# Settling the attention output chunk by chunk inside the pass of a graph network kernel

**Trace summary.** How to read it: one execution, slowest core, us unless ns; L and a number is a source line. 1 busy time by engine, 2 the same in 40 slices (tenths; PEclk the granted TensorE clock), 3 DMA queues, 4 the chain that set the end, 5 groups by cost and what they waited for, 6 DMA issues and landing times. The chain is left out here.

```text
span 2026.2 us, 43212 instructions
## 1 busy us (share of the span) xinstructions
PE 1706.1 (84%) x13175; PEld 1364.0 (67%) x13175; DVE 1445.0 (71%) x4926; ACT 991.8 (49%) x2598; POOL 976.4 (48%) x998
## 2 busy tenths in 40 slices
PE   6699889888883799999557999967589999299996
PEld 5588778777773567677554888856468888166664
DVE  4798889888886999996666666655766664744656
ACT  2466556555654666664305777631277775411000
POOL 3777777777773000000366777735677774300000
PEclk9899999999996899999658999976699999699998
DMA  6877668777760345553352111108221111344542
GB/s 188 228 211 230 202 203 237 203 221 219 207 197 13 108 170 182 200 172 150 119 135 62 46 42 42 47 14 214 57 66 43 42 42 36 123 163 185 196 163 88
DMA packets 145072, 276.88 MB, mean 137 GB/s; under 512 B 28295, under 2 KB 88333, under 8 KB 141556
## 3 DMA queue, kind: packets, MB, share of 16 engines
q1 hardware_dynamic: 105102, 191.71, 29.4%
q0 software_dynamic: 35456, 79.88, 14.8%
q10 hardware_dynamic: 4278, 2.42, 0.5%
HBM read 228.82 MB, written 45.08 MB: 135 GB/s over the span
## 5 line engine op out<-in xcount | busy, mean ns | idle before, releaser
L1023 POOL DMA_INDIRECT gated_rows<-p_tab,src_idx x416 | 430.4, 1035 | 142.9 <-issue 131.6
L1387 POOL DMA_INDIRECT ring<-table,src_idx x384 | 379.2, 988 | 150.1 <-issue 93.3
L2230 PE MATMUL bank<-counts,mean_xs 128*128 128x416 bf16 (+2 forms) x1350 | 219.3, 321 | 31.8 <-DVE mean_xs L1718 31.8
L1121 ACT ACTIVATE gated_sig<-gated_pre 128x512 f32<-128x512 f32 x208 | 131.2, 631 | 209.5 <-DVE gated_pre L1193 205.4
L1052 PE MATMUL bank<-gated_wide_q,gated_comb 128*128 128x256 f32 x832 | 218.1, 385 | 3.6 <-DMA gated_wide_q<-q_tab 3.6
L2230 PEld LDWEIGHTS bank<-counts,mean_xs 128*128 128x128 bf16 x1350 | 126.1, 97 | 115.9 <-issue 34.1
L1566 PEld LDWEIGHTS bank<-attention_counts,h_sb 128*128 128x128 f32 x900 | 157.5, 190 | 63.6 <-ACT attention_counts L1531 5.1
L1566 PE MATMUL bank<-attention_counts,h_sb 128*128 128x232 f32 (+1 forms) x900 | 191.9, 341 | 3.5 <-DVE attention_counts L1621 3.0
L1193 DVE TENSOR_TENSOR gated_pre<-bank,gated_rows 128x512 f32<-128x512 f32 x208 | 142.8, 686 | 70.8 <-PE bank L1052 34.0
L1555 PE MATMUL bank<-attention_wide_b,scratch 128*128 128x400 f32 x448 | 188.4, 502 | 0.0
L1501 ACT ACTIVATE scratch<-attention_plain,w_c 128x128 f32<-128x128 bf16 x448 | 153.5, 391 | 33.0 <-issue 22.7
(11 more groups left out here) (417 smaller groups left out, 3958.9 us busy)
## 6 DMA issues: line engine op xcount, KB each, us to landing
counts<-count_tabs SPq DMA_DIRECT2D x16, 2675.0 KB, 9.5
scratch<-in_edge_attr_dram SPq DMA_DIRECT2D x51, 512.0 KB, 3.9
count_tabs<-mean_counts SPq DMA_DIRECT2D x8, 2675.0 KB, 11.0
gated_relr<-rel_rows SPq DMA_DIRECT2D x104, 128.0 KB
gated_ids<-id_rows SPq DMA_DIRECT2D x26, 512.0 KB
gated_wide_q<-q_tab SPq DMA_DIRECT2D x208, 64.0 KB
attend_hot_lo<-low_hots SPq DMA_DIRECT2D x52, 256.0 KB, 3.7
gated_ea<-in_edge_attr_dram SPq DMA_DIRECT2D x51, 256.0 KB, 3.0
```

The lines of the kernel that those rows point to most:

```text
L1023: pool.indirect_dma_start(out=rows[:, q % TICKS, c, :], out_offset=None, in_=p_tab, in_offset=bass.IndirectOffsetOnAxis(ap=src_idx[:, b, j ...
L1121: act.activation(flat(sig[:, q % 4, :, :]), flat(pre[:, q % 2, :, :]), ACT.Sigmoid).then_inc(sig_ready, 1)
L1387: pool.indirect_dma_start(out=rows[:, n % RING, j, :], out_offset=None, in_=table, in_offset=bass.IndirectOffsetOnAxis(ap=src_idx[:, gathe ...
L2230: mm = pe.matmul(BANKS_D[q % ND][:, 0:width], xs[l][:, m // 3, m % 3, :], counts[:, s % 2, m // 3, at:at + width], start=(m == 0), stop=(m ...
```

**Starting point.**

- median of 3 runs: 2030.41 us (2030.04 to 2035.61)
- profiled execution: 2028.14 us, span 2026.2 us
- busy in the span: PE 84%, DVE 71%, ACT 49%, POOL 48%
- PE busy tenths, 40 slices of 50.65 us: 6699889888883799999557999967589999299996
- granted TensorE clock, tenths of full: 9899999999996899999658999976699999699998
- first attention pass, stage behind it: slices 22 to 27
- second attention pass, stage behind it: slices 29 to 35
- the two count tables loaded in the second stage: 2675 KB each, 13.1 us from issue to landing

**Computes.**

```python
def _gat_layer(x, src, dst, edge_attr, W, att_s, att_d, We, att_e, b):
    ...
    h = x @ W
    a_s = h @ att_s
    a_d = h @ att_d
    a_e = ea @ We @ att_e
    alpha = jax.nn.leaky_relu(a_s[src] + a_d[dst] + a_e, NEG_SLOPE)
    m = jax.ops.segment_max(alpha, dst, num_segments=n)
    ex = jnp.exp(alpha - m[dst])
    w = ex / jax.ops.segment_sum(ex, dst, num_segments=n)[dst]
    return jax.ops.segment_sum(w[:, None] * h[src], dst, num_segments=n) + b
h = _gat_layer(x, src, dst, edge_attr, W1, a1s, a1d, We1, ae1, b1)
h = jax.nn.relu(h)
return _gat_layer(h, src, dst, edge_attr, W2, a2s, a2d, We2, ae2, b2)
...
x = _layernorm(x + _L2_gnn_ref(x, edge_index, edge_attr_128, ...), axis=-1)
```

**Modification.** The seven chunks that the first seven blocks complete (tiles 0 to 19) are settled inside the pass: TensorE transposes a chunk at a fixed step, and in the steps behind it ACT scales it and DVE joins, adds bias and makes relu or residual, statistics and norm. The softmax shares are made in three parts of the node tiles, at steps 35, 57 and 76, from auxiliary rows whose gathers begin at gathered batch 12 (16 before). The gathered sums use one bank of PSUM, where they used two, and the other is for the transposes. In the stage behind the pass the last five tiles are left, in chunks of three and two. POOL does no part of it any more, and the norm is made by other instructions (bn_aggr, and the norm of every tile on DVE). The result is in y_sb, so that the stages behind read y_sb where they read cur or x_sb, and the one-hot tiles of the pass lie in cur.

```diff
+    SETTLED = CHUNK[0:LEAP]
+    UNSETTLED = [slice(DONE[LEAP - 1], DONE[LEAP - 1] + 3), slice(DONE[LEAP - 1] + 3, NT)]
+    BY_THIRD = [slice(0, DONE[2]), slice(DONE[2], DONE[5]), slice(DONE[5], NT)]
+    STEPS_A = NDW + A_BLOCKS[LAST - 1][1]
+    VEC_AT = {35: 0, 57: 1, 76: 2}
+    SETTLE_AT = {s: c for c, s in enumerate((37, 51, 65, 79, 90, 101, 108))}
+    assert len(SETTLE_AT) == LEAP and max(SETTLE_AT) + 7 < STEPS_A
+    assert all(s > ATP * (c + 2) + 2 for s, c in list(SETTLE_AT.items())[0:5])
...
+    def settle_parts(sb, sem, l, chunks, banks, both, bias):
+
+        first, n_chunks = chunks[0].start, len(chunks)
+        tiles = chunks[-1].stop - first
+        flipped, taken, shared, joined = sem("own_flipped"), sem("own_taken"), sem("own_shared"), sem("own_joined")
+        if l == 2:
+            stats, mean_var = sb("stats", [P, tiles, 6]), sb("mean_var", [P, tiles, 2])
+            var, root_, rstd, fix = [sb(n, [P, tiles]) for n in ("var", "root", "rstd", "fix")]
+            told, gathered, var_ready, root_ready, normed = [sem(f"own_{n}") for n in ("told", "gathered", "var_ready", "root_ready", "normed")]
+
+        def tiles_of(c):
+            return range(chunks[c].start, chunks[c].stop)
+
+        def upto(c, r):
+            return r * tiles + chunks[c].stop - first
+
+        def here(c):
+            return slice(chunks[c].start - first, chunks[c].stop - first)
+
+        def place(c, r):
+            return banks[(r * n_chunks + c) % len(banks)]
+
+        def flip(pe, c, r=0):
+            before = r * n_chunks + c - len(banks)
+            if before >= 0:
+                pe.wait_ge(taken, upto(before % n_chunks, before // n_chunks))
+            for i, t in enumerate(tiles_of(c)):
+                mm = pe.transpose(place(c, r)[:, i * P:(i + 1) * P], acc[:, t * P:(t + 1) * P], ident[:, :])
+            mm.then_inc(flipped, 1)
+
+        def scale(act, c, r=0):
+            act.wait_ge(flipped, r * n_chunks + c + 1)
+            for i, t in enumerate(tiles_of(c)):
+                act.activation(y_sb[:, t, :], place(c, r)[:, i * P:(i + 1) * P], ACT.Copy, scale=both[:, 0, t:t + 1]).then_inc(taken, 1)
+
+        def share_own(dve, c, r=0):
+            dve.wait_ge(taken, upto(c, r))
+            for t in tiles_of(c):
+                dve.scalar_tensor_tensor(out=y_sb[:, t, :], in0=h_sb[:, t, :], scalar=both[:, 1, t:t + 1],
+                                         in1=y_sb[:, t, :], op0=ALU.mult, op1=ALU.add).then_inc(shared, 1)
+
+        def join_own(dve, c, r=0):
+            k, before = chunks[c], 2 * (r * n_chunks + c)
+            dve.wait_ge(shared, upto(c, r))
+            dve.tensor_tensor(y_sb[:, k, :], y_sb[:, k, :], over(bias[:, :], k.stop - k.start), ALU.add).then_inc(joined, 1)
+            dve.wait_ge(joined, before + 1)
+            if l == 1:
+                dve.tensor_scalar(y_sb[:, k, :], y_sb[:, k, :], 0.0, None, ALU.max).then_inc(joined, 1)
+            else:
+                dve.tensor_tensor(y_sb[:, k, :], y_sb[:, k, :], x_sb[:, k, :], ALU.add).then_inc(joined, 1)
+
+        def measure_own(dve, c, r=0):
+            k = here(c)
+            dve.wait_ge(joined, 2 * (r * n_chunks + c) + 2)
+            for t in tiles_of(c):
+                dve.bn_stats(stats[:, t - first, :], y_sb[:, t, :]).then_inc(told, 1)
+            for t in tiles_of(c):
+                dve.wait_ge(told, r * tiles + t - first + 1)
+                dve.bn_aggr(mean_var[:, t - first, :], stats[:, t - first, :]).then_inc(gathered, 1)
+            dve.wait_ge(gathered, upto(c, r))
+            dve.tensor_scalar(var[:, k], mean_var[:, k, 1], EPS, None, ALU.add).then_inc(var_ready, 1)
+
+        def root_own(act, c, r=0):
+            act.wait_ge(var_ready, r * n_chunks + c + 1)
+            act.activation(root_[:, here(c)], var[:, here(c)], ACT.Sqrt).then_inc(root_ready, 1)
+
+        def fix_own(dve, link, c, r=0):
+            k = here(c)
+            dve.wait_ge(root_ready, r * n_chunks + c + 1)
+            link(dve.reciprocal(rstd[:, k], root_[:, k]))
+            link(dve.tensor_tensor(fix[:, k], rstd[:, k], rstd[:, k], ALU.mult))
+            link(dve.tensor_tensor(fix[:, k], fix[:, k], var[:, k], ALU.mult))
+            link(dve.tensor_scalar(fix[:, k], fix[:, k], -0.5, 1.5, ALU.mult, ALU.add))
+            link(dve.tensor_tensor(rstd[:, k], rstd[:, k], fix[:, k], ALU.mult))
+
+        def norm_own(dve, c, r=0):
+            for t in tiles_of(c):
+                dve.tensor_scalar(y_sb[:, t, :], y_sb[:, t, :], mean_var[:, t - first, 0:1], rstd[:, t - first:t - first + 1],
+                                  ALU.subtract, ALU.mult).then_inc(normed, 1)
...
-            plain = sb("plain", [P, LR, 2, P], BF16)
-            wide_a, wide_b = sb("wide_a", [P, WR, NT * WA]), sb("wide_b", [P, WR, NT * WB])
+            wide_at, plain_at = WR * NT * WA, WR * NT * (WA + WB)
+            wide_a = flat_of(cur)[:, 0:wide_at].rearrange("p (r n) -> p r n", r=WR)
+            wide_b = flat_of(cur)[:, wide_at:plain_at].rearrange("p (r n) -> p r n", r=WR)
+            plain = flat_of(cur)[:, plain_at:plain_at + LR * P].bitcast(BF16).rearrange("p (r c n) -> p r c n", r=LR, c=2)
...
-            BANKS_D, BANKS_G, BANKS_C, SPARE = [bank[0], bank[1]], [bank[2], bank[3]], bank[4:4 + CR], bank[1]
+            BANKS_D, BANK_G, BANKS_C, SPARE = [bank[0], bank[1]], bank[2], bank[4:4 + CR], bank[1]
+            flip, scale, share_own, join_own, measure_own, root_own, fix_own, norm_own = settle_parts(sb, sem, l, SETTLED, [bank[3]], both, bias)
...
-            AUX_FROM = NGB // 3
+            AUX_FROM = NGB // 4
...
+                    def settle_step(s):
+                        if s in VEC_AT:
+                            act.wait_ge(ready, 2 * VEC_AT[s] + 1)
+                            k = BY_THIRD[VEC_AT[s]]
+                            act.activation(both[:, :, k], both[:, :, k], ACT.Exp).then_inc(exp_ready, 1)
+                        if s - 1 in SETTLE_AT:
+                            if s - 1 == min(SETTLE_AT):
+                                act.wait_ge(aux_stored, 16)
+                            act.wait_ge(ready, 2 * third_of(SETTLED[SETTLE_AT[s - 1]].start) + 2)
+                            scale(act, SETTLE_AT[s - 1])
+                        if l == 2 and s - 5 in SETTLE_AT:
+                            root_own(act, SETTLE_AT[s - 5])
...
-                        if n > 1:
-                            pe.wait_ge(added, added_at["gathered", n - 2])
+                        if n > 0:
+                            pe.wait_ge(added, added_at["gathered", n - 1])
...
+                        if s in SETTLE_AT:
+                            c = SETTLE_AT[s]
+                            pe.wait_ge(added, max(added_at["dense", c], added_at["gathered", (c + 1) * AG - 1]))
+                            flip(pe, c)
...
+                    def weights_from(p):
+                        k = BY_THIRD[p]
+                        dve.wait_ge(aux_in[p], 16 * (k.stop - k.start))
+                        link(dve.tensor_tensor(al[:, k], a_s[:, k], a_d[:, k], ALU.add))
+                        link(dve.tensor_tensor(most[:, k], aux_n[:, k, 2], rdeg[:, k], ALU.mult))
+                        link(dve.tensor_tensor(most[:, k], most[:, k], has[:, k], ALU.mult))
+                        link(dve.tensor_tensor(al[:, k], al[:, k], most[:, k], ALU.add))
+                        link(dve.scalar_tensor_tensor(out=al[:, k], in0=al[:, k], scalar=SLOPE, in1=al[:, k], op0=ALU.mult, op1=ALU.max))
+                        link(dve.tensor_scalar(most[:, k], has[:, k], -1.0, BIG, ALU.add, ALU.mult))
+                        link(dve.tensor_tensor(m[:, k], most[:, k], aux_n[:, k, 1], ALU.add))
+                        link(dve.tensor_tensor(most[:, k], m[:, k], al[:, k], ALU.max))
+                        link(dve.tensor_tensor(both[:, 0, k], m[:, k], most[:, k], ALU.subtract))
+                        dve.tensor_tensor(both[:, 1, k], al[:, k], most[:, k], ALU.subtract).then_inc(ready, 1)
+
+                    def weights_of(p):
+                        k = BY_THIRD[p]
+                        dve.wait_ge(exp_ready, p + 1)
+                        link(dve.tensor_tensor(den[:, k], aux_n[:, k, 0], both[:, 0, k], ALU.mult))
+                        link(dve.tensor_tensor(den[:, k], den[:, k], both[:, 1, k], ALU.add))
+                        link(dve.reciprocal(den[:, k], den[:, k]))
+                        link(dve.tensor_tensor(both[:, 0, k], both[:, 0, k], den[:, k], ALU.mult))
+                        dve.tensor_tensor(both[:, 1, k], both[:, 1, k], den[:, k], ALU.mult).then_inc(ready, 1)
+
+                    def settle_step(s):
+                        if s in VEC_AT:
+                            weights_from(VEC_AT[s])
+                        if s - 1 in VEC_AT:
+                            weights_of(VEC_AT[s - 1])
+                        if s - 2 in SETTLE_AT:
+                            if s - 2 == min(SETTLE_AT):
```

(111 more changed lines are left out.)

77 lines of the change are left out of this document (22 added, 55 removed).

**Effect.** The edit cost 2.2% of the run time.

The changed kernel takes 2075.6 us (median of 8 runs, 2069.04 to 2078.72) against 2030.23 us of the kernel before beside it: ratio 1.0217, 95% interval 1.0197 to 1.0237. It is 45 us slower; about 28 us faster was forecast.

A forecast was written before the change was run, and what follows sets the result against it. The prediction took the matrix engine to bound both attention passes, and serial DVE, ACT and POOL chains the stages behind. Its sum was 2030.4 - 39 + 5 + 5 + 1, about 2002 us, 8 in 10 between 1990 and 2018.

The forecast's parts named there:

- the forecast had 10: In the two attention passes: 5 us for 40 transposes on TensorE and 5 us of PE stalls.
- the stages behind the passes would give back 39 us: Two serial stages behind the attention passes: 22.0 us estimated to become 7.5, 38.1 to become 14, giving back about 39 us.
- the transposes would cost about 5 us on TensorE: In the passes, 40 transposes come back on the bound engine at 0.12 us each, about 5 us.
- The 1 us for late count tables: Behind the second pass, two count tables may arrive just after the shorter second stage: 1 us.
- idle time of DVE and ACT was taken for room: In each pass, some 110 us of idle time takes DVE's moved work; ACT has room for scalings and few loads.
- 5 us put down for all of TensorE's waits: In the passes, 5 us of PE stalls: wide tiles made only two steps ahead, one bank for gathered sums.
- estimates of 20 and 43: Work moved to DVE, by estimate: 20 us in the first attention pass and 43 us in the second.
- The strongest way to slower: Late aux gather or settling burst in DVE's in-order queue: 14 chunks stall TensorE 3 us or more, about 2039 us; slower 0.04.

**Why the prediction was wrong.**

The main cause of the slowdown is that the two attention passes grew by 82 us, where the forecast had 10: work was put into a loop, and moved within it, in which DVE, ACT and TensorE wait for each other. That is more than twice the 38.6 us saved behind them. Edits that take the changes apart show three parts, and they add up in either order. First, DVE's add of a gathered sum stands right behind a join (DVE's addition of one column of counts to what ACT copied out) instead of behind the making of a hot tile (the one-hot tile that sorts gathered rows to nodes). Alone, with nothing else changed, this took 2058.75 us against 2029.71, and 29 us in the passes. Second, one bank of PSUM instead of two for the gathered sums: 10 us more, both without settling in the pass and with it. Third, the settling in the pass: 42 to 43 us, so that the shorter stages do not quite pay for it. The first two are 39 of the 45 us of net loss; the third is why nothing was gained without them either, 2036.01 us against 2032.48.

- That the stages behind the passes would give back 39 us was right: 22.0 us became 6.5, and 38.1 became 15.0, against estimates of 7.5 and 14.
- That the transposes would cost about 5 us on TensorE was nearly right: 40 of them are 6.6 us of busy time. The 1 us for late count tables did not come: the first matmul that uses them starts 2.87 us after the stage in both kernels.
- The step that failed is that idle time of DVE and ACT was taken for room, with 5 us put down for all of TensorE's waits. The forecast counted some 110 us of it a pass; its own rows give 105 for DVE and 84 for ACT. But the two engines hold each other up in their own order: DVE joins what ACT copied and makes a hot tile, ACT weighs it, and only then weighs the lo tiles, the one-hot tiles that TensorE's counts wait for. In the kernel before, ACT sat idle 41.3 us of the first pass for these hot tiles and only 21.0 us for TensorE. The first is latency inside a loop and no slack. With the add moved they were 69.2 and 7.3 us, and the pass was 16 us longer.
- The moved add and the single bank had no term but a share of those 5 us. The move cost 29 us, of which 21 were one register load, no longer covered by a DVE instruction. It shows as 0.63 us of idle time before an add, and 69 of the 96 adds of both passes had such idle time, 45.9 us in all. With the load alone put ahead of the join, the same kernel took 2039.12 us. The bank cost 10.
- The settling in the pass had 5 us for its transposes and a share of 5 us for stalls, and cost 42 to 43. The amount of moved work was not what was wrong: DVE got 16 and 37 us more, against estimates of 20 and 43. In the changed kernel it went, as far as ACT's waits show, into late hot tiles. Against a kernel with the moved add and the one bank but no settling, ACT waits 23.5 us more for them over both passes, works 15.6 us more and waits 10.6 us for the softmax shares.
- How the settling's cost divides was measured only in the changed kernel with two banks for the sums and the add back in its old place, 2036.01 us. With the shares left out as well it took 2000.52 us. There all the tile work of transposing, scaling, joining and norming costs 8 us, and the shares 36. Those are 15 small DVE operations with an Exp of ACT between them. In this kernel's first pass DVE waited 13.8 us for late auxiliary rows, and ACT, whose Exp stands in its queue, 20.1 us for DVE. In the changed kernel, with its longer passes, DVE waited for no such row.
- The strongest way to slower was a late gather or a burst of settling in DVE's queue, with 3 us of stall for each of 14 chunks: 2039 us. That the third part alone measured 2036.01 us is near it in part by luck, for there the six share computations stalled, and the tile work of the 14 chunks cost 8 us and not 42. It did not have the moved add or the bank, which took the time to 2075.6 us, and slower got 0.04 of the chance.

After the result I put the 46.1 us that the gathered sums wait for DVE's add down to the single bank. This fell too: with two banks again, that wait was gone, and the time fell by 13 us only, to 2062.66 us.

The Trainium skill, in PSUM — Partial Sum Buffer, section Engine vs sequencer instructions, says "ScalarE/VectorE/GpSimdE queues are strict FIFO." This case's traces agree: with the add moved, ACT's idle time for hot tiles rose by 28 us in the first pass, and at 1203.65 us, for one, it waited 0.70 us for a hot tile although DVE had finished a lo tile at 1202.54, which ACT weighed only after the hot one. The same page, section PSUM bank collisions raise a hardware error, says that two engines that touch one bank in the same partitions at once collide, even in different columns. By that, two column ranges of one bank would not have spared the hand-over; no run here shows it.

What stays open: the 8 us of the moved add that are not the register load; how the 36 us of the shares divide between late rows, chain and table loads; and how the 42 us of settling divide in the changed kernel itself, where no part was left out. With the rows begun two batches earlier 9 us came back, but DVE still waited 8.7 us in the first pass. That kernel took 2024.26 us against 2030.39 before, so the idea gains 6 us once the add, the bank and the start of the gathers are put right, and not the 28 that were forecast.

**What to carry to other kernels.**

Idle time of an engine is slack only where the idle ends by the engine that bounds the stage; idle that ends by another helper engine is latency of a loop, and what is put into that loop can be paid for at every turn. When independent work goes into a tuned loop, look first at what moved to make room for it (an add one step later, a buffer given away), for that can cost more than the work. Load an index register ahead of a semaphore wait or behind a long instruction, and keep chains of small operations that cross two engines out of in-order queues that feed TensorE.

**What the runs showed of the hardware.**

- A register load behind a wait of DVE shows as 0.63 us of idle time that no semaphore ends; behind a DVE instruction of 0.42 us most of it disappears (9.5 us for the 96 adds of both passes, against 45.9).
- With more short idle gaps of TensorE its granted clock was lower: 16 us idle in the two passes of 526 went with 1.00, and 66 us in 607 with 0.97, and the mean 400-column count matmul went from 502 to 523 ns. That the gaps lowered the clock was not tested by itself; two passes with 30 us idle each had 0.97 and 0.99.
- In a stretch of 35 us POOL issued an indirect gather every 1.2 to 1.5 us (0.94 to 1.19 us and 0.30 between them). With one more gather for each batch of four, a batch takes 6.4 us, and a pass that used one every 5.9 us waited for rows.
- A table load of ACT takes 1.28 us: five of them in the second pass where Exp and Sqrt took turns, one where the Exp was left out.
